# The experts' biases as three 16-bit products of split gates and split biases, one expert step later

## The chip, the cores and the metric

The kernel runs on the 8 cores of one Trainium2 chip. Every core does the same program on its own four of the 32 sequences; no core waits for another. The time is that of the slowest core, in device microseconds (us). Each core has TensorE (PE, matrix products into the PSUM banks), VectorE (DVE), ScalarE (ACT), GpSimd (POOL) and SyncE (SP, which issues the loads and stores). They run side by side, each through its own list of instructions in the order written, and wait for each other on semaphores.

## The reference

Two layers, each an attention over a context and a feed-forward part, on x of 32 x 128 x 128. The part that matters here is the last one, a mixture of 8 experts (T tokens, D = 128, H = 512, E = 8, two experts per token):

```
gates = softmax(x @ Wg + bg)                      # T x 8
g     = gates on the two largest, scaled to sum 1 # T x 8, zero elsewhere
h     = gelu(einsum('btd,edh->bteh', x, W1) + b1)
eo    = einsum('bteh,ehd->bted', h, W2) + b2      # b2: 8 x 128
x     = x + einsum('bte,bted->btd', g, eo)
```

The experts' biases b2 thus enter as one small product: g (tokens x 8) times b2 (8 x 128), added to the sum over the experts.

## The kernel before

Each core holds its tokens as 4 blocks of 128 columns, in two halves p = 0 and 1 of 256 columns. Up to about 84 us it does both attentions and the first feed-forward part; the first layer 1 of an expert is already among the last attention work. Then comes the experts' loop: 16 steps s, step s being half s // 8 and expert s % 8. No planner orders it; the order is written out by hand, on each engine apart.

The large products are done in 16 bits: a factor in 32 bits is split into an upper half (rounded to 16 bits) and a lower half (the rest), and `split_mm` (L631) makes three 16-bit products of them, upper times upper, upper times lower, lower times upper. Weights are scaled by 256 before they are split, and the scale is taken out later.

One step s, by engine:

- PE (loop in the function of the tensor block): layer 1 of step s+2 (L632 to L634: 4 chunks of 3 products, 256 columns), then in some steps an extra, then layer 2 of step s (L676 to L678: 24 products of 128 columns). Layer 2 of step s waits for both halves of the hidden tile of step s and for the combine of step s-2, whose bank it takes over.
- ACT: four gelus of step s out of PSUM (L961), then the upper half of that hidden tile (L975).
- DVE: the lower half of the hidden tile of step s+2 (`split_h`, L1259), then `combine(s)` (L1275: the result of layer 2, two blocks, times the gate, added to the accumulator), then extras.
- GpSimd: the splits of the experts' weights, w1 and w2 (L305 to L337); they are done for all but the last two experts before the loop. Ahead of the last ones GpSimd waits for the gates (`d_gate`).

The extras that the change touches, for half p: PE turns the gates of the half into PSUM bank 6, 8 rows x 256 columns (`turn_gates`, L700, PE's steps 1 and 9). ACT copies them to `gT` with the scale 256 (`copy_gates`, L952, ACT's steps 3 and 11). PE multiplies them with b2 in 32 bits, two blocks (`expert_biases`, L707), in its steps 2 and 10 between layer 1 and layer 2. DVE adds the result from PSUM to the accumulator (`add_expert_biases`, L1281) after the combine in its steps 3 and 10. b2 is loaded by SP last of all loads, 4 KB (L271). The gates carry a factor 1/256 in the kernel, which undoes the scale of w2; the scale 256 of `copy_gates` undoes that for the biases.

Of the kernel before, what the change touches and what calls it, by code (L numbers as in the profile page):

```python
# [18 lines left out]
F16 = mybir.dt.float16  # L19
I32 = mybir.dt.int32  # L20
U32 = mybir.dt.uint32
ALU = mybir.AluOpType
ACT = mybir.ActivationFunctionType
# [3 lines left out]
P = 128  # L27
B = 32
J = B // CORES
N = J * P  # L30
# [3 lines left out]
JP = J // 2  # L34
HALF = N // 2
# [5 lines left out]
E, HID = 8, 512  # L41
# [3 lines left out]
WKVSCALE = 256  # L45
W1SCALE = 256
W2SCALE = 256
SCALE_A = P ** -0.5
SCALE_C = DH ** -0.5

# [29 lines left out]
def build(nc, t, out):  # L80
    with ExitStack() as ctx:
        def sb(name, shape, dt=F32):
            return ctx.enter_context(nc.sbuf_tensor(name, shape, dt))
# [4 lines left out]
        def blk(a, j, n=1):  # L88
            return a[:, P * j:P * (j + n)]
# [7 lines left out]
        b2e = sb("b2e_sb", [E, P])  # L97
# [82 lines left out]
        g12 = sb("g12", [P, 2, J])  # L180
        gm = sb("gm", [P, 2, J, E])
        gw = sb("gw", [P, J, E])
        gT = sb("gT", [E, N])
        acc = vA

        ps = ctx.enter_context(nc.psum_tensor("ps", [P, 8, N], F32))
# [1 line left out]
        def bank(b):  # L188
            return ps[:, b, :]

        def pair(a, p):
            return a[:, HALF * p:HALF * (p + 1)]
# [10 lines left out]
        L1, L2, GT, LOGITS, TURN_D = (0, 1, 2, 3), (4, 5), 6, 7, (1, 7)  # L203


        ld_x, ld_ctx, ld_wa, ld_wa2, ld_rows, ld_cols, ld_b2e, ld_wk, ld_wv, ld_wq, ld_wo = map(sem, (
            "ld_x", "ld_ctx", "ld_wa", "ld_wa2", "ld_rows", "ld_cols", "ld_b2e", "ld_wk", "ld_wv", "ld_wq", "ld_wo"))
# [21 lines left out]
        e_hi, e_split, d_hi, d_lo, d_x32, d_lg, d_lgs, d_gap, d_tanh, d_gate, d_gt, d_gtc, d_b2, d_b2a = map(sem, (  # L229
            "e_hi", "e_split", "d_hi", "d_lo", "d_x32", "d_lg", "d_lgs", "d_gap", "d_tanh", "d_gate", "d_gt", "d_gtc", "d_b2",  # L230
            "d_b2a"))
        d_l1, d_g, d_hhi, d_hlo, d_l2, d_comb = map(sem, ("d_l1", "d_g", "d_hhi", "d_hlo", "d_l2", "d_comb"))

        def result(s, i):
# [45 lines left out]
        def _(pool):  # L280
            own = Own(pool, pool_own)
# [14 lines left out]
            def invert(n, p, scale=1.0, add=LN_EPS):  # L296

                s = slice(JP * p, JP * (p + 1))
                pool.wait_ge(var_d, 2 * (n - 1) + p + 1)
                own.did(pool.tensor_scalar(var[:, s], mv[:, s, 1], scale, add, ALU.mult, ALU.add))  # L300
                own.after()
                pool.tensor_tensor(rstd[:, s], var[:, s], power[:, :], ALU.pow).then_inc(rstd_d, 1)
# [4 lines left out]
            def scale_w2(e):  # L307
                return own.did(pool.tensor_scalar(w2raw[:, e, :], w2raw[:, e, :], float(W2SCALE), 0.0, ALU.mult, ALU.add))  # L308

# [37 lines left out]
            def go_on(steps, n):  # L347
                for _ in range(n):
                    next(steps, None)

            def add_bias(bias, normed, mark):

                pool.wait_ge(xn_ok, normed)
                xv = x[:, :].rearrange("p (j d) -> p j d", j=J)
                pool.tensor_tensor(xv, xv, bias.unsqueeze(1).to_broadcast([P, J, P]), ALU.add).then_inc(mark, 1)
# [28 lines left out]
            for u in range(2 * UNITS):  # L384
                if u == 4:
                    own.after(gated)
                    add_bias(boC[:, :], 3 * J, bias_c)

                if u == 12:
                    invert(NORM_D, 0)  # L390
                pool.wait_ge(c_rec, u + 1)
                pv = pr[:, u % 4, :].rearrange("p (a n) -> p a n", n=P)
                pool.tensor_tensor(pv, pv, prec[:, u % 4, :].unsqueeze(2).to_broadcast([P, 4, P]),  # L393
                                   ALU.mult).then_inc(c_norm, 1)
                if u <= 10:
                    go_on(rest, 1)
            pool.wait_ge(d_gate, 1)
            go_on(rest, 4)
            invert(NORM_D, 1)
# [6 lines left out]
        def _(pe):  # L406
# [75 lines left out]
            for j in range(J):  # L482
                ins = pe.matmul(blk(bank(VA), j), blk(ctxT, j), wvo[:, 0:P], start=True, stop=True)
# [33 lines left out]
            for p in range(2):  # L517
                pe.wait_ge(xT_ok, 3 + p)
                for b in ((SB_DVE, SB), (SB, SB_DVE))[p]:
                    ins = pe.matmul(ps[M * p:M * (p + 1), b, 0:HALF], win, pair(x32, p), start=True, stop=True)  # L520
# [3 lines left out]
            for h in range(PE_H):  # L524
# [3 lines left out]
                          stop=(h == PE_H - 1)).then_inc(b_mac, 1)  # L528
# [3 lines left out]
            for p in range(2):  # L532
                for i in range(JP):
                    ins = pe.matmul(blk(bank(OB[p]), i), blk(gB[M * p:M * (p + 1), :], i),
                                    rows[M * p:M * (p + 1), R_WOUT * P:(R_WOUT + 1) * P], start=True, stop=True)
# [100 lines left out]
            def layer1(s):  # L636
                p, e = divmod(s, E)
                pe.wait_ge(e_split, e + 1)
                if e == 0:

                    pe.wait_ge(d_lo, p + 1)
                if s == 0:

                    pe.wait_ge(c_exp, 2 * UNITS)
                for c in range(HC):
                    if s == 0 and L1[c] == TURN_D[0]:

                        pe.wait_ge(d_x32, 1)
                    if s >= 1:

                        pe.wait_ge(d_g, HC * (s - 1) + c + 1)
                    w = slice(P * c, P * (c + 1))
                    split_mm(bank(L1[c])[:, 0:HALF], w1hi[:, e, w], w1lo[:, e, w], pair(xhi, p), pair(xlo, p)).then_inc(d_l1, 1)
# [48 lines left out]

            def expert_biases(p):
                pe.wait_ge(d_gtc, p + 1)
                pe.wait_ge(ld_b2e, 16)
                for i in range(JP):
                    ins = pe.matmul(blk(bank(GT), i), blk(gT, JP * p + i), b2e[:, :], start=True, stop=True)  # L707
                ins.then_inc(d_b2, 1)

            def turn_d(p):  # L710
# [42 lines left out]
            for s in range(STEPS):  # L753
                if s + 2 < STEPS:
                    layer1(s + 2)
                if s == 1:
                    turn_gates(0)
                elif s == 2:
                    expert_biases(0)
                elif s == 4:  # L760
                    turn_d(1)
                elif s == 6:
                    logits(1)
                elif s == E + 1:
                    turn_gates(1)
                elif s == E + 2:
                    expert_biases(1)
                layer2(s)

# [2 lines left out]
        def _(act):  # L772
# [27 lines left out]
            def upper_w2(e):  # L800
                act.wait_ge(ld_e[e], 32)
                act.activation(w2hi[:, e, :], w2raw[:, e, :], ACT.Copy, scale=float(W2SCALE)).then_inc(e_hi, 1)

# [15 lines left out]
            def copy_sa(p):  # L819
                act.wait_ge(a_s, p + 1)  # L820
                act.activation(pair(sA, p), bank(SA[p])[:, 0:HALF], ACT.Copy, scale=SCALE_A).then_inc(a_sc, 1)

# [126 lines left out]

            def copy_gates(p):  # L950
                act.wait_ge(d_gt, p + 1)
                act.activation(pair(gT, p), bank(GT)[0:E, 0:HALF], ACT.Copy, scale=float(W2SCALE)).then_inc(d_gtc, 1)  # L952

            for s in range(STEPS):
                if s >= 3:
# [2 lines left out]
                for c in range(HC):  # L958
# [3 lines left out]
                                   scale=1.0 / W1SCALE, bias=cols[:, C_MB1 + k:C_MB1 + k + 1]).then_inc(d_g, 1)  # L962
# [20 lines left out]
        def _(dve):  # L983
            own = Own(dve, dve_own)
# [204 lines left out]
            def go_on(steps, n=1):  # L1189
                for _ in range(n):  # L1190
                    next(steps, None)
# [74 lines left out]
            def combine(s):  # L1266
# [5 lines left out]
                for i in range(JP):  # L1272
# [2 lines left out]
                    dve.scalar_tensor_tensor(blk(acc, j), result(s, i), gw[:, j, e:e + 1], blk(acc if e else x, j),  # L1275
                                             ALU.mult, ALU.add).then_inc(d_comb, 1)

            def add_expert_biases(p, s):
                dve.wait_ge(d_b2, p + 1)
                dve.wait_ge(d_comb, JP * (s + 1))  # L1280
                dve.tensor_tensor(pair(acc, p), pair(acc, p), bank(GT)[:, 0:HALF], ALU.add).then_inc(d_b2a, 1)  # L1281
                dve.wait_ge(d_b2a, p + 1)

            def bcast(a):
# [25 lines left out]
            def gates(p):  # L1310
                js = slice(JP * p, JP * (p + 1))
                dve.wait_ge(d_tanh, p + 1)
                for k in range(2):
                    sign = 0.5 / W2SCALE if k == 0 else -0.5 / W2SCALE
                    own.did(dve.tensor_scalar(g12[:, k, js], gt[:, js], sign, 0.5 / W2SCALE, ALU.mult, ALU.add))
                own.after()
# [11 lines left out]
            for s in range(STEPS):  # L1328
                last = s + 2 == STEPS - 1
                if s + 2 < STEPS and not last:  # L1330
                    split_h(s + 2)
                if s < 4:
                    go_on(steps, 1)
                combine(s)
                if last:
                    split_h(s + 2)
                if s < 3:
                    go_on(steps, 0)
                if s == 3:
                    add_expert_biases(0, s)  # L1340
                elif s == 4:
                    split_x(1)
                elif s == 5:
                    gap(1)
                elif s == E - 1:
                    gates(1)
                elif s == E + 2:
                    add_expert_biases(1, s)


# [52 lines left out]
```

## Time and profile before

| | |
|---|---|
| median of 3 runs | 131.8 us (131.71 to 131.95) |
| profiled execution | 132.03 us |
| its span, slowest core | 130.2 us (the cores 129.2 to 130.2) |
| PE busy | 121.3 us, 93%, 1164 instructions |
| ACT busy | 104.4 us, 80% |
| DVE busy | 92.6 us, 71% |
| GpSimd busy | 69.0 us, 53% |

The span runs from the first to the last instruction of the core; some time lies around it. Matmuls overlap in PE: a recorded 0.22 us of a product is from its start to its modelled end, and the next starts before that. What a product costs in a dense stream is therefore read from start to start. On the other engines too, records of neighbours overlap by a few hundredths.

### The profile page before, as it was taken

Reading aid. Unit: us, or ns where it says so; the run is one execution under the profiler, and the core shown is the slowest. Engines: PE = TensorE matmul, PEld = TensorE weight load, DVE = VectorE, ACT = ScalarE, POOL = GpSimd, SP = SyncE. Lnnn points to the kernel's source line nnn. Section 1 sums busy time; section 2 is a strip of 40 time slices with the busy share of each in tenths; the row PEclk is TensorE's granted clock in tenths of the full one; section 3 lists DMA queues with packets and bytes.
Section 4 is the critical chain, followed back from the end, with each engine's and each line's share of the span. In section 5 each row is a group of like instructions: output and inputs, shape, how many; then the busy total and the mean of one; then the engine's idle time right before and its main releaser. Section 6 shows DMA issues by size and latency. Waiting matters only on the chain.

```text
span 130.2 us, 3279 instructions; the slowest of 8 cores (129.2 to 130.2 us)
## 1 busy us (share of the span) xinstructions
PE 121.3 (93%) x1164; PEld 93.9 (72%) x1164; DVE 92.6 (71%) x283; ACT 104.4 (80%) x296; POOL 69.0 (53%) x86
## 2 busy tenths in 40 slices
PE   6987999899999989889999979999999999999992
PEld 2355644465356657768888859999899999989992
DVE  0757998297742788748668885579888896656783
ACT  4158977998678882997988997899899989989940
POOL 0019896799579997999897460069580000000000
DMA  4892077999600000000000000000000000100001
GB/s 127 150 336 110 4 176 252 332 284 338 235 0 0 3 5 0 0 0 8 0 3 5 0 0 0 5 0 0 5 0 0 8 0 0 45 3 0 5 0 40
DMA packets 4352, 8.07 MB, mean 62 GB/s; under 512 B 616, under 2 KB 1392, under 8 KB 4336
## 3 DMA queue, kind: packets, MB, share of 16 engines
q1 hardware_dynamic: 4336, 7.86, 20.2%
q8 instruction: 9, 0.15, 0.5%
q14 instruction: 7, 0.06, 0.2%
HBM read 7.60 MB, written 0.26 MB: 60 GB/s over the span
## 4 chain that ended last, share of the span: by engine, by line
PE 64%; POOL 11%; DVE 8%; ACT 7%; DMA 4%; issue 3%; SPq 1%; DVEq 0%; POOLq 0%; ACTq 0%
POOL pr L393 6%; PE ps L676 6%; PE ps L632 6%; PE ps L678 6%; PE ps L677 5%; PE ps L633 5%; PE ps L634 5%; PE ps L626 5%; DMA ctxT_sb<-ctxT 4%; PE ps L609 4%; PE ps L595 4%; PE ps L584 3%; PE ps L553 3%; DVE ps L1105 2%; POOL w1lo L331 2%
## 5 line engine op out<-in xcount | busy, mean ns | idle before, releaser
L903 ACT ACTIVATE pr<-ps,nmax 128x128 f32<-128x128 f32 x64 | 22.6, 375 | 5.6 <-DVE nmax L1149 5.6
L1259 DVE TENSOR_TENSOR kT<-kT 128x1024 f16<-128x1024 f32 x10 | 14.0, 1402 | 7.1 <-ACT kT L975 7.1
L393 POOL TENSOR_TENSOR pr<-pr,prec 128x512 f32<-128x512 f32 x16 | 16.6, 1040 | 4.1 <-DVE prec L1157 3.9
L961 ACT ACTIVATE kT<-ps,cols_sb 128x256 f32<-128x256 f32 x44 | 17.2, 472 | 1.7 <-PE ps L634 1.6
L632 PE MATMUL ps<-xhi,w1hi 128*128 128x256 f16 x64 | 17.4, 273 | 0.0
L633 PE MATMUL ps<-xlo,w1hi 128*128 128x256 f16 x64 | 17.4, 272 | 0.0
L634 PE MATMUL ps<-xhi,w1lo 128*128 128x256 f16 x64 | 17.4, 272 | 0.0
L676 PE MATMUL ps<-w2hi,kT 128*128 128x128 f16 x88 | 15.3, 219 | 0.1
L677 PE MATMUL ps<-w2lo,kT 128*128 128x128 f16 x88 | 15.3, 219 | 0.0
L678 PE MATMUL ps<-w2hi,kT 128*128 128x128 f16 x88 | 15.3, 219 | 0.0
L1149 DVE TENSOR_REDUCE nmax<-ps 128x4 f32<-128x512 f32 x16 | 10.8, 677 | 5.8 <-PE ps L584 5.8
L1164 DVE COPY pts<-ps 128x512 f32<-128x512 f32 x16 | 11.0, 685 | 5.0 <-PE ps L595 5.0
L903 ACT ACTIVATION_READ_ACCUMULATOR pr<-ps,nmax 128x1 f32 x64 | 13.7, 214 | 0.0
L595 PE MATMUL ps<-wa_sb,pr 128*128 128x128 f32 x64 | 10.2, 282 | 2.2 <-POOL pr L393 2.2
L975 ACT ACTIVATE kT<-kT 128x1024 f16<-128x1024 f32 x11 | 11.6, 1057 | 0.7
L337 POOL TENSOR_TENSOR w2lo<-w2raw,w2hi 128x512 f16<-128x512 f32 x8 | 11.2, 1403 | 0.0
L595 PEld LDWEIGHTS ps<-wa_sb,pr 128*128 128x128 f32 x64 | 7.0, 141 | 4.5 <-POOL pr L393 3.7
L308 POOL TENSOR_SCALAR w2raw<-w2raw 128x512 f32<-128x512 f32 x8 | 5.0, 619 | 9.5 <-DVE gw L1320 8.3
L331 POOL TENSOR_TENSOR w1lo<-w1raw,w1hi 128x512 f16<-128x512 f32 x8 | 9.3, 1157 | 0.4 <-DVE xn L1016 0.4
L584 PE MATMUL ps<-kT,qT 64*128 64x128 f32 x128 | 9.3, 285 | 0.0
L584 PEld LDWEIGHTS ps<-kT,qT 64*128 64x128 f32 x128 | 7.8, 187 | 1.8 <-issue 1.8
L676 PEld LDWEIGHTS ps<-w2hi,kT 128*128 128x128 f16 x88 | 8.7, 99 | 0.5 <-issue 0.3
(163 smaller groups left out, 334.8 us busy)
## 6 DMA issues: line engine op xcount, KB each, us to landing
w1raw<-w SPq DMA_DIRECT2D x8, 256.0 KB, 7.8
w2raw<-w SPq DMA_DIRECT2D x8, 256.0 KB, 9.0
wk_sb<-wk SPq DMA_DIRECT2D x1, 512.0 KB, 6.5
wv_sb<-wv SPq DMA_DIRECT2D x1, 512.0 KB, 7.9
wq_sb<-wq SPq DMA_DIRECT2D x1, 512.0 KB, 7.2
wo_sb<-wo SPq DMA_DIRECT2D x1, 512.0 KB, 10.1
wa_sb<-wa SPq DMA_DIRECT2D x2, 192.0 KB, 5.2
rows_sb<-rows SPq DMA_DIRECT2D x1, 320.0 KB, 6.9
```

The lines of the kernel that those rows point to most:

```text
L393: pool.tensor_tensor(pv, pv, prec[:, u % 4, :].unsqueeze(2).to_broadcast([P, 4, P]), ALU.mult).then_inc(c_norm, 1)
L584: ins = pe.matmul(blk(bank(2 * (n % 2) + e), a), qT[r, 4 * g + a, P * j:P * (j + 1)], kT[r, 4 * g + a, P * j:P * (j + 1)], start=True, sto ...
L595: ins = pe.transpose(blk(bank(PT[u % 2]), a), blk(pr[:, u % 4, :], a), ident)
L632: pe.matmul(dst, wh, ah, start=True, stop=False)
L633: pe.matmul(dst, wh, al, start=False, stop=False)
L634: return pe.matmul(dst, wl, ah, start=False, stop=True)
L676: pe.matmul(result(s, i), hh, w2hi[:, e, w], start=(c == 0), stop=False)
L677: pe.matmul(result(s, i), hh, w2lo[:, e, w], start=False, stop=False)
L678: ins = pe.matmul(result(s, i), hl, w2hi[:, e, w], start=False, stop=(c == HC - 1))
L903: ins = act.activation(blk(pr[:, u % 4, :], a), blk(bank(u % 4), a), ACT.Exp, scale=-1.0, bias=nmax[:, u % 4, a:a + 1], accum_out=psums[:, ...
L961: act.activation(hid[s % 3][:, c, :], bank(L1[c])[:, 0:HALF], ACT.Gelu, scale=1.0 / W1SCALE, bias=cols[:, C_MB1 + k:C_MB1 + k + 1]).then_i ...
L1259: dve.tensor_tensor(hlo[s % 3], hid[s % 3], hhi[s % 3], ALU.subtract).then_inc(d_hlo, 1)
```

## The change

The gates of a half are kept as an upper and a lower 16-bit half, `ghi` and `glo`, and so is b2, scaled by 256, as `b2hi` and `b2lo`. ACT's copy writes `ghi`. DVE makes `glo` from the same PSUM bank (`lower_gates`), at the end of its steps 2 and 10. GpSimd scales and splits b2 after its work on the attention and ahead of its wait for the gates. PE's `expert_biases` makes three 16-bit products per block instead of the 32-bit one, waits for `glo` and for the split of b2, and stands in PE's steps 3 and 11 instead of 2 and 10. DVE's add takes the scale out, and its second place moves from step 10 to step 11.

```
+        ghi = sb("ghi", [E, N], F16)
+        glo = sb("glo", [E, N], F16)
+        b2hi = sb("b2hi", [E, P], F16)
+        b2lo = sb("b2lo", [E, P], F16)
...
+            pool.wait_ge(ld_b2e, 16)
+            own.did(pool.tensor_scalar(b2e[:, :], b2e[:, :], float(B2SCALE), 0.0, ALU.mult, ALU.add))
+            own.after()
+            own.did(pool.tensor_scalar(b2hi[:, :], b2e[:, :], 1.0, 0.0, ALU.mult, ALU.add))
+            own.after()
+            pool.tensor_tensor(b2lo[:, :], b2e[:, :], b2hi[:, :], ALU.subtract).then_inc(b2_split, 1)
             pool.wait_ge(d_gate, 1)
...
             def expert_biases(p):
                 pe.wait_ge(d_gtc, p + 1)
-                pe.wait_ge(ld_b2e, 16)
+                pe.wait_ge(d_gtl, p + 1)
+                pe.wait_ge(b2_split, 1)
                 for i in range(JP):
-                    ins = pe.matmul(blk(bank(GT), i), blk(gT, JP * p + i), b2e[:, :], start=True, stop=True)
+                    j = JP * p + i
+                    ins = split_mm(blk(bank(GT), i), blk(ghi, j), blk(glo, j), b2hi[:, :], b2lo[:, :])
                 ins.then_inc(d_b2, 1)
...
                 if s == 1:
                     turn_gates(0)
-                elif s == 2:
+                elif s == 3:
                     expert_biases(0)
...
                 elif s == E + 1:
                     turn_gates(1)
-                elif s == E + 2:
+                elif s == E + 3:
                     expert_biases(1)
                 layer2(s)
...
-                act.activation(pair(gT, p), bank(GT)[0:E, 0:HALF], ACT.Copy, scale=float(W2SCALE)).then_inc(d_gtc, 1)
+                act.activation(pair(ghi, p), bank(GT)[0:E, 0:HALF], ACT.Copy, scale=float(W2SCALE)).then_inc(d_gtc, 1)
...
+            def lower_gates(p):
+                dve.wait_ge(d_gtc, p + 1)
+                dve.scalar_tensor_tensor(pair(glo, p), bank(GT)[0:E, 0:HALF], float(W2SCALE), pair(ghi, p), ALU.mult,
+                                         ALU.subtract).then_inc(d_gtl, 1)
+
             def add_expert_biases(p, s):
                 dve.wait_ge(d_b2, p + 1)
                 dve.wait_ge(d_comb, JP * (s + 1))
-                dve.tensor_tensor(pair(acc, p), pair(acc, p), bank(GT)[:, 0:HALF], ALU.add).then_inc(d_b2a, 1)
+                dve.scalar_tensor_tensor(pair(acc, p), bank(GT)[:, 0:HALF], 1.0 / B2SCALE, pair(acc, p), ALU.mult,
+                                         ALU.add).then_inc(d_b2a, 1)
...
                 combine(s)
...
+                if s == 2:
+                    lower_gates(0)
+                elif s == E + 2:
+                    lower_gates(1)
                 if s == 3:
                     add_expert_biases(0, s)
...
-                elif s == E + 2:
+                elif s == E + 3:
                     add_expert_biases(1, s)
```

## Rows read from the trace of the kernel before

**Rows 1.** The page: span, PE's busy time, DMA's busy tenths in 40 slices.
```profile
span 130.2 us, 3279 instructions; the slowest of 8 cores (129.2 to 130.2 us)
...
PE 121.3 (93%) x1164; PEld 93.9 (72%) x1164; DVE 92.6 (71%) x283; ACT 104.4 (80%) x296; POOL 69.0 (53%) x86
...
DMA  4892077999600000000000000000000000100001
```

**Rows 2.** Chain of waits: shares by engine; then start us, us, what.
```profile
PE 64%; POOL 11%; DVE 8%; ACT 7%; DMA 4%; issue 3%; SPq 1%; DVEq 0%; POOLq 0%; ACTq 0%
...
23.26 0.36 DVE xn L1016
23.66 0.59 PE ps L412 x2
```

**Rows 3.** Windows: length, busy PE, PEld, DVE, ACT, POOL, granted clock, DMA share, GB/s.
```profile
84.00:97.00 13.00, 13.00 (x165) 12.06 (x165) 11.24 (x22) 12.29 (x26) 9.93 (x9) 1.00 0.00 1
...
117.00:126.00 9.00, 9.00 (x131) 8.60 (x129) 6.62 (x13) 7.75 (x16) 0.00 (x0) 1.00 0.01 2
```

**Rows 4.** Timeline of PE, first instruction of blocks: start us, us, what, shapes.
```profile
90.56 0.27 PE L632 MATMUL ps<-xhi,w1hi 128*128 128x256 f16 x1
...
91.97 0.71 PE L707 MATMUL ps<-b2e_sb,gT 8*128 8x128 f32 x4
92.61 0.23 PE L676 MATMUL ps<-w2hi,vC 128*128 128x128 f16 x1
...
93.96 0.27 PE L632 MATMUL ps<-xhi,w1hi 128*128 128x256 f16 x1
...
95.27 0.22 PE L676 MATMUL ps<-w2hi,kT 128*128 128x128 f16 x1
...
113.43 0.27 PE L632 MATMUL ps<-xhi,w1hi 128*128 128x256 f16 x1
...
115.47 0.23 PE L676 MATMUL ps<-w2hi,kT 128*128 128x128 f16 x1
...
118.13 0.22 PE L676 MATMUL ps<-w2hi,vC 128*128 128x128 f16 x1
```

**Rows 5.** Timeline of DVE, splits and combines of steps 4/2 and 12/10.
```profile
94.11 2.07 DVE L1259 TENSOR_TENSOR kT<-kT 128x1024 f16<-128x1024 f32 x1 [0.32 <-ACT kT L975]
96.11 0.59 DVE L1275 SCALAR_TENSOR_TENSOR vA<-ps,gw,vA 128x128 f32<-128x128 f32 x2
...
117.04 1.23 DVE L1259 TENSOR_TENSOR kT<-kT 128x1024 f16<-128x1024 f32 x1 [1.37 <-ACT kT L975]
118.18 0.60 DVE L1275 SCALAR_TENSOR_TENSOR vA<-ps,gw,vA 128x128 f32<-128x128 f32 x2
```

**Rows 6.** Timeline of ACT: upper half of step 4, gelus of 5 and 12.
```profile
93.02 1.06 ACT L975 ACTIVATE kT<-kT 128x1024 f16<-128x1024 f32 x1
94.55 1.57 ACT L961 ACTIVATE vC<-ps,cols_sb 128x256 f32<-128x256 f32 x4 [0.47 <-PE ps L634]
...
114.29 1.57 ACT L961 ACTIVATE kT<-ps,cols_sb 128x256 f32<-128x256 f32 x4 [0.40 <-PE ps L634]
```

**Rows 7.** Timeline of GpSimd: the end of its wait, its last instruction.
```profile
85.68 0.62 POOL L308 TENSOR_SCALAR w2raw<-w2raw 128x512 f32<-128x512 f32 x1 [8.26 <-DVE gw L1320]
...
95.06 2.14 POOL L337 TENSOR_TENSOR w2lo<-w2raw,w2hi 128x512 f16<-128x512 f32 x1
```

**Rows 8.** Single lines of DVE: duration ns min/median/max, first and last start, shapes.
```profile
L1123 DVE SCALAR_TENSOR_TENSOR gB<-ps,ownB x1: 424/424/424, 31.2 to 31.2; 128x256 f32<-128x256 f32 x1
...
L1246 DVE TENSOR_TENSOR xlo<-ps,xhi x2: 414/414/415, 77.5 to 101.7; 128x256 f16<-128x256 f32 x2
...
L1281 DVE TENSOR_TENSOR vA<-vA,ps x2: 422/422/422, 99.1 to 118.9; 128x256 f32<-128x256 f32 x2
```

**Rows 9.** The load of b2 on SP's queue, columns as in rows 8.
```profile
L271 SPq DMA_DIRECT2D b2e_sb<-b2e x1: 808/808/808, 26.2 to 26.2; - x1
```

**Rows 10.** Waits of PE: total us, times, longest us.
```profile
PE ps L595 <- POOL pr L393: 2.2, 4, 0.8
```

More of the change, by code:

```diff
@@ L47 @@
 W2SCALE = 256
+B2SCALE = 256
 SCALE_A = P ** -0.5
@@ L182, in build @@
         gw = sb("gw", [P, J, E])
-        gT = sb("gT", [E, N])
+        ghi = sb("ghi", [E, N], F16)
+        glo = sb("glo", [E, N], F16)
+        b2hi = sb("b2hi", [E, P], F16)
+        b2lo = sb("b2lo", [E, P], F16)
         acc = vA
@@ L231, in build @@
             "d_b2a"))
+        d_gtl, b2_split = map(sem, ("d_gtl", "b2_split"))
         d_l1, d_g, d_hhi, d_hlo, d_l2, d_comb = map(sem, ("d_l1", "d_g", "d_hhi", "d_hlo", "d_l2", "d_comb"))
```

## The prediction

> **What bounds the kernel now.** I read the page first: a span of 130.2 us, TensorE (PE) busy for 93% of it [rows 1]. The profiled execution took 132.03 us, so 1.8 us lie around the span; it stands 0.23 above the median of 131.8. Next the chain of waits: 64% of it is PE's own work, no other engine has more than 11% [rows 2]. Then the windows over the experts' loop: PE 13.00 of 13.00 us busy, ScalarE (ACT) 12.29, VectorE (DVE) 11.24; from 117 to 126 us PE is again busy for 9.00 of 9.00, the granted clock 1.00 [rows 3]. So in this loop a wait or an instruction of PE goes into the time one to one, ACT is a close second, and DVE has the slack in sum. But a sum says nothing of *when* DVE is free, so I went through PE, DVE and ACT in order of time around the two places that the diff touches [rows 4 to 6].
>
> How a step runs: in step s PE does layer 1 of step s+2 (12 products, 93.96 to 95.27), then layer 2 of step s (24 products, 92.61 to 93.96, 1.35 us, 0.056 each) [rows 4]. DVE in its step s first splits the hidden tile of s+2, for which it needs ACT's upper half of s+2, and only then combines step s. DVE's step s therefore ends late: its combine of step 2 is at 96.11 to 96.70, when PE has long finished layer 2 of step 2 (93.96) and all of layer 1 of step 5 (95.27) [rows 4, 5].
>
> **The change, part by part.**
>
> *PE's bias products.* Old: 4 recorded 32-bit passes; with them layer 2 begins at 92.61. Without them it would begin when layer 1 ends: 90.56 plus the length of a layer 1 block (95.27 − 93.96 = 1.31) = 91.87. So the old products cost 0.74 us each time, twice [rows 4]. New: 6 products of 16 bits with 128 columns; nearest rows are layer 2's, 0.056 each, so 6 × 0.056 = 0.34. Bounds: nothing (they have 8 rows only) and the old 0.74. I take 0.34, being the same kind, width and number of passes per product. PE's work falls by 2 × 0.40 = 0.80 us.
>
> The Trainium skill ("TensorE: Matmul & The Clock Gate", section "Back-to-back issue gap") gives about 81 ns per matmul in a sustained stream of weight loads and 128-column products; the loop's own 0.056 disagrees, and the rows decide. By the page's figure six would be 0.49 (an estimate), and the sum 0.3 higher.
>
> *The new wait of PE, first pass.* The lower halves of the gates are made by DVE after its combine of step 2, and PE asks for them in its step 3, after layer 1 of step 5 and ahead of layer 2 of step 3. When does each get there?
> PE: in step 2 the old products are gone, so layer 1 of step 5 ends at 95.27 − 0.74 = 94.53. It waits for nothing new on the way.
> DVE: none of what precedes is moved by this. ACT's upper half of step 4 still runs from 93.02 to 94.08 [rows 6], since layer 1 of step 4 lies ahead of the removed products. DVE's split of step 4 starts at 94.11 and takes 2.07, against 1.23 for the same split at 117.04 [rows 5]: GpSimd's lower half of the last expert (95.06, 2.14 us) lies beside it [rows 7]. Then the two combines at 96.11. A combine pair gives way after 0.52 of its 0.60 (records overlap by some 0.08, as split and combine do: 94.11 + 2.07 = 96.18 against 96.11). So lower_gates starts at 96.63.
> Its cost: 256 columns, one operand in PSUM. Rows: 0.414 for the 16-bit subtraction of this shape, 0.424 for a scalar_tensor_tensor with a PSUM operand [rows 8]; bounds 0.41 and 0.60 (the combine pair); I take 0.42. It ends at 97.05. PE starts 0.04 after a DVE result (23.26 + 0.36 to 23.66 [rows 2]): 97.09.
> PE therefore stands from 94.53 to 97.09, 2.56 us, with layer 2 of step 3 and everything behind it queued. Then 0.34 of products: layer 2 of step 3 begins at 97.43 instead of 95.27: **+2.16 us**.
>
> *Second pass.* The same at DVE's step 10 and PE's step 11. The combine of step 10 is at 118.18 [rows 5], so lower_gates runs from 118.70 to 119.12, PE goes on at 119.16, and with 0.34 layer 2 of step 11 begins at 119.50 instead of 118.13 [rows 4]: **+1.37**, in the frame of the old trace; PE stands there from 117.40 (118.13 less the old products' 115.47 − 113.43 − 1.31 = 0.73) to 119.16, 1.76 us. GpSimd is done by then, so the split costs its plain 1.23. PE's phase against ACT can differ by the time it gets there: the first gelu of step 12 came 114.29 − 113.43 = 0.86 after its layer 1 began, that of step 5 94.55 − 93.96 = 0.59 [rows 4, 6]; without these 0.27 it is +1.1. I take the middle, **+1.25**.
>
> *Can the loop give it back?* No PE idle is left between or behind the two places [rows 3], ACT waits with PE while PE stands, and afterwards each step is again 1.31 + 1.35 = 2.66 of PE work. So the two delays add: 2.16 + 1.25 = 3.41.
>
> *Costed at nothing.* The add of the biases becomes a scalar_tensor_tensor: 0.424 against 0.422 [rows 8]; the second one moves by a step, to where DVE has 2.4 of 9.0 us free [rows 3]. ACT's copy of the gates only changes the type of its output. GpSimd's three new instructions on 8 × 128 cost between nothing and the 0.62 of a 128 × 512 one each, up to 1.9 us in all; they lie in the 8.26 us for which GpSimd waits before 85.68 [rows 7]. They now wait for the load of b2, issued at 26.2 [rows 9], and the transfers are over by slice 11, some 36 us [rows 1], while GpSimd gets there at 85.68 − 8.26 = 77.42. Behind them in GpSimd's queue is the split of the last two experts; without that cover up to 1.9 us would come ahead of work that starts at 85.68 and is first needed by layer 1 of step 6, behind 95.27.
>
> **Sum.** 132.03 + 3.41 = 135.44 for an execution like the profiled one; against the median, 131.8 + 3.4 = **135.2 us**. About 0.3 us (0.2%) is what a measurement of this kernel tells from no change.
>
> **Rivals.**
> (a) *No wait of PE (other side).* If lower_gates ended before 94.53 and 117.40, only the products would count: −0.80, 131.0 us. It decides where DVE's combine of step 2 ends ahead of PE's layer 1 of step 5. For it: DVE is busy only 11.24 of 13.00. Against: DVE would have to be 2.5 and 1.8 us earlier, while it starts the split within 0.03 of ACT's result (94.08 to 94.11) and works through; ACT itself follows PE. A later phase of PE could hide a part, not all. 5%, of which 1% ends within 0.2%.
> (b) *GpSimd does not collide with the split of step 4.* Then the split takes 1.23, lower_gates is 0.84 earlier, 134.4 us. For it: only a shift of some 1 us is needed. Against: GpSimd's last expert is started by DVE's normalization just before that same split, so both move together, and nothing before it is changed. 12%.
> (c) *PE's clock falls behind the stall.* In the rows the clock is 1.00 throughout [rows 3], and PE's longest wait on a release in the middle of the kernel is 0.8 us [rows 10]; 2.5 us is longer than that, so the trace can't exclude it. At 1.2 GHz instead of 2.4 a step of PE would cost 2.66 more; one such step takes the time to 137.9 us. 7%. The Trainium skill ("TensorE: Matmul & The Clock Gate", "The HAM clock gate") has an idle PE fall to the half clock and need sustained work to come back. No run here has yet shown it.
> (d) The forecast, two stalls of about 2.6 and 1.6 to 1.8 us: 76%.
>
> **How the numbers follow.** The forecast's own bounds: products from 0 to 0.74 (−0.68 to +0.80 for both), lower_gates at 0.60 (+0.36), second stall 1.1 to 1.37 (∓0.14). Not all at their end together, that is 134.4 to 136.4. With (b) inside and some room below, the range is 133.9 to 136.5; (c) and (a) stay outside, 12% with a few per cent of the forecast's tails. Faster 4%, same 1%, slower 95%.
>
> **What the changed profile would show.** PE with two gaps in the loop, ahead of the first 8-row products, ended by DVE's new line: 2.6 us near 94.5, 1.5 to 1.8 us some 23 us later; the new products at about 0.34 for six; DVE's new line at 0.42 right behind a combine; the split of step 4 still above 2 us; GpSimd's instructions before 80 us with nothing waiting for them; the rest of the loop at 2.66 per step, clock 1.00. The prediction is wrong if PE shows no gap there, if a gap is given back further down, or if the clock drops behind it.

## The result and the profile after

The changed kernel takes 138.33 us (138.19 to 138.6), the kernel before 131.88: a ratio of 1.0493 (95% interval 1.0473 to 1.0514), 6.45 us more, where 3.4 were forecast and 136.5 was the upper end. The direction and the two gaps of PE are as forecast; nearly half of the loss is something else. Of the runs below, two executions, of 146.4 and 151.61 us, had the cores 0 to 3 at a granted clock of only 0.82 to 0.91 and stand in no ratio. The first view that shows it is the list of the cores of the profiled execution (span, mean granted clock of TensorE); before, all cores stood at 0.999 or 1.000 and between 129.2 and 130.2 us.

```profile
core 0: 136.8 us, clock 0.975
core 1: 135.2 us, clock 0.987
core 2: 134.9 us, clock 0.987
core 3: 134.0 us, clock 1.000
core 4: 135.3 us, clock 0.987
core 5: 136.5 us, clock 0.975
core 6: 135.4 us, clock 0.987
core 7: 136.2 us, clock 0.975
```

All cores run the same list of instructions, and the spans sort by the clock: 134.0 at 1.000, 134.9 to 135.4 at 0.987, 136.2 to 136.8 at 0.975. In the three further executions the slowest core again stood at 0.975, with 136.4 to 136.6 us. So one core shows the waits alone, and core 0 the waits and what comes on top.

**The waits, on core 3** (clock 1.000). PE's timeline, the first instruction of each block (start us, length us, what, idle before it); the changed kernel's L643 to L645 are the three products of `split_mm`, L687 to L689 layer 2:

```profile
90.47 0.27 PE L643 MATMUL ps<-xhi,w1hi 128*128 128x256 f16 x1
...
93.12 0.27 PE L643 MATMUL ps<-xhi,w1hi 128*128 128x256 f16 x1
...
97.04 0.21 PE L643 MATMUL ps<-b2hi,ghi 8*128 8x128 f16 x1 [2.45 <-issue]
...
97.46 0.23 PE L687 MATMUL ps<-w2hi,kT 128*128 128x128 f16 x1
...
100.34 0.22 PE L687 MATMUL ps<-w2hi,kT 128*128 128x128 f16 x1
...
121.42 0.21 PE L643 MATMUL ps<-b2hi,ghi 8*128 8x128 f16 x1 [1.66 <-issue]
...
121.84 0.23 PE L687 MATMUL ps<-w2hi,vC 128*128 128x128 f16 x1
```

From layer 1 of step 4 to layer 2 of step 3 it is 97.46 − 90.47 = 6.99 us, against 95.27 − 90.56 = 4.71 before [rows 4]: +2.28. To layer 2 of step 11 it is 31.37 against 27.57: +3.80, so the second place adds 1.52. The profile names no releaser for the gaps ("issue"); DVE's timeline of the same core does:

```profile
94.02 2.07 DVE L1272 TENSOR_TENSOR kT<-kT 128x1024 f16<-128x1024 f32 x1 [0.32 <-ACT kT L988]
96.02 0.59 DVE L1288 SCALAR_TENSOR_TENSOR vA<-ps,gw,vA 128x128 f32<-128x128 f32 x2
96.54 0.40 DVE L1293 SCALAR_TENSOR_TENSOR glo<-ps,ghi 8x256 f16<-8x256 f32 x1
...
120.92 0.40 DVE L1293 SCALAR_TENSOR_TENSOR glo<-ps,ghi 8x256 f16<-8x256 f32 x1
```

The split of step 4 at 2.07, the combine pair, then the lower half of the gates until 96.94: [rows 5] with one instruction more, and PE goes on 0.10 after it.

**The clock, on core 0.** The same places in PE's timeline:

```profile
96.64 0.21 PE L643 MATMUL ps<-b2hi,ghi 8*128 8x128 f16 x1 [2.45 <-issue]
...
97.30 0.29 PE L687 MATMUL ps<-w2hi,kT 128*128 128x128 f16 x1
...
99.83 0.42 PE L643 MATMUL ps<-xhi,w1hi 128*128 128x256 f16 x1
...
101.52 0.22 PE L687 MATMUL ps<-w2hi,kT 128*128 128x128 f16 x1
```

The gap is the same to the hundredth. But behind it the 24 products of layer 2 take 99.83 − 97.30 = 2.53 us instead of 1.35: PE runs at 1.2 GHz instead of 2.4 for a while. The window from 97 to 98 us has the granted clock at half (the columns are named below):

```profile
97.00:98.00 1.00, 1.00 (x11) 0.81 (x9) 0.79 (x1) 0.00 (x0) 0.00 (x0) 0.50 0.00 0
```

From the first product of the biases to layer 2 of step 4 it is 4.88 us, on core 3 100.34 − 97.04 = 3.30: the fall costs **1.58 us**. The windows show it without any arithmetic (length, busy PE, PEld, DVE, ACT, POOL, each with its number of instructions, granted clock, DMA share, GB/s); here cores 3, 1, 0 and 5 in turn, first the stretch with the first gap, then that with the second:

```profile
94.00:104.00 10.00, 7.55 (x105) 6.90 (x103) 6.92 (x12) 6.94 (x16) 3.11 (x2) 1.00 0.00 0
118.00:130.00 12.00, 10.34 (x147) 9.42 (x143) 7.30 (x15) 8.83 (x17) 0.00 (x0) 1.00 0.00 1
...
94.00:104.00 10.00, 7.56 (x106) 6.94 (x104) 6.95 (x13) 6.92 (x15) 2.71 (x2) 1.00 0.00 0
118.00:130.00 12.00, 10.34 (x120) 8.95 (x118) 6.07 (x11) 8.51 (x16) 0.00 (x0) 0.86 0.01 1
...
94.00:104.00 10.00, 7.55 (x81) 6.89 (x80) 5.37 (x9) 5.44 (x12) 2.71 (x2) 0.83 0.00 0
118.00:130.00 12.00, 10.34 (x118) 8.96 (x117) 6.21 (x12) 8.52 (x18) 0.00 (x0) 0.86 0.01 2
...
94.00:104.00 10.00, 7.55 (x65) 6.45 (x64) 4.76 (x8) 4.82 (x10) 2.65 (x2) 0.66 0.00 0
118.00:130.00 12.00, 10.34 (x138) 9.46 (x136) 7.00 (x12) 9.37 (x20) 0.00 (x0) 1.00 0.01 2
```

The busy times of PE are alike; the number of instructions that fit and the clock are not. Core 3 has no fall, core 1 one behind the second gap, core 0 one behind each. The second on core 0, from its first bias product at 122.60 to layer 1 of step 15 at 128.68, is 6.08 against 121.42 to 125.84, 4.42, on core 3: 1.66. Core 5 stands at 0.975 as core 0 does, but has only one fall, behind the first gap, and it lasts about twice as long: from its first bias product at 96.58 to that of the second place at 123.90 it is 27.32, against 24.38 on core 3, so 2.94 us. In this execution the clock fell behind the first gap on four of the eight cores and behind the second on five.

The sum for core 0: 3.80 of waits + 1.58 + 1.66 = 7.04; its span went from 129.8 to 136.8. (Core 3's went up by 4.7, not 3.8, because its loop also began 0.8 later than in the execution before; such starts differ from core to core.)

What else was to be seen: GpSimd's three new instructions, its timeline on core 3:

```profile
77.30 0.29 POOL L403 TENSOR_SCALAR b2e_sb<-b2e_sb 8x128 f32<-8x128 f32 x1
77.67 0.29 POOL L405 TENSOR_SCALAR b2hi<-b2e_sb 8x128 f16<-8x128 f32 x1
78.04 0.42 POOL L407 TENSOR_TENSOR b2lo<-b2e_sb,b2hi 8x128 f16<-8x128 f32 x1
85.59 0.62 POOL L313 TENSOR_SCALAR w2raw<-w2raw 128x512 f32<-128x512 f32 x1 [7.13 <-DVE gw L1339]
```

They take 1.16 us out of a wait that was 8.26 [rows 7] and is still 7.13: nothing waits for them.

### The profile page after: what moved, and what is told of

The parts are those of the page before. It is cut to its first block, busy times and chain, and to the rows that moved or that the text cites. A ratio compares the mean times of both kernels' runs of the same rounds, so it can differ in the third digit from the quotient of the medians.

```text
span 136.8 us, 3292 instructions; the slowest of 8 cores (134.0 to 136.8 us)
## 1 busy us (share of the span) xinstructions
PE 123.4 (90%) x1168; PEld 95.8 (70%) x1168; DVE 93.5 (68%) x285; ACT 104.8 (77%) x296; POOL 69.9 (51%) x89
## 4 chain that ended last, share of the span: by engine, by line
PE 63%; POOL 11%; DVE 8%; ACT 6%; issue 6%; DMA 4%; SPq 1%; DVEq 0%; POOLq 0%; ACTq 0%
PE ps L643 6%; PE ps L687 6%; POOL pr L398 6%; PE ps L645 6%; PE ps L644 6%; PE ps L688 6%; PE ps L689 6%; PE ps L637 4%; DMA ctxT_sb<-ctxT 4%; PE ps L620 4%; PE ps L606 4%; PE ps L595 3%; PE ps L564 3%; DVE ps L1118 2%; POOL w1lo L336 2%
## 5 line engine op out<-in xcount | busy, mean ns | idle before, releaser
L643 PE MATMUL ps<-xhi,w1hi 128*128 128x256 f16 x64 | 18.2, 284 | 0.0
L644 PE MATMUL ps<-xlo,w1hi 128*128 128x256 f16 x64 | 18.1, 283 | 0.0
L645 PE MATMUL ps<-xhi,w1lo 128*128 128x256 f16 x64 | 18.0, 282 | 0.0
L687 PE MATMUL ps<-w2hi,kT 128*128 128x128 f16 x88 | 16.5, 228 | 0.1
L688 PE MATMUL ps<-w2lo,kT 128*128 128x128 f16 x88 | 16.5, 228 | 0.0
L689 PE MATMUL ps<-w2hi,kT 128*128 128x128 f16 x88 | 16.4, 228 | 0.0
L1288 DVE SCALAR_TENSOR_TENSOR vA<-ps,gw,vA 128x128 f32<-128x128 f32 x28 | 8.6, 344 | 4.0 <-PE ps L689 3.9
L974 ACT ACTIVATE vC<-ps,cols_sb 128x256 f32<-128x256 f32 x20 | 8.1, 473 | 3.1 <-PE ps L645 2.9
L687 PEld LDWEIGHTS ps<-w2hi,kT 128*128 128x128 f16 x88 | 9.1, 104 | 0.6 <-issue 0.5
L1272 DVE TENSOR_TENSOR vC<-vC 128x1024 f16<-128x1024 f32 x5 | 6.7, 1330 | 4.0 <-ACT vC L988 4.0
```

The lines of the kernel that those rows point to most:

```text
L643: pe.matmul(dst, wh, ah, start=True, stop=False)
L644: pe.matmul(dst, wh, al, start=False, stop=False)
L645: return pe.matmul(dst, wl, ah, start=False, stop=True)
L687: pe.matmul(result(s, i), hh, w2hi[:, e, w], start=(c == 0), stop=False)
L688: pe.matmul(result(s, i), hh, w2lo[:, e, w], start=False, stop=False)
L689: ins = pe.matmul(result(s, i), hl, w2hi[:, e, w], start=False, stop=(c == HC - 1))
```

## The experiments

The theory after this result: one DVE instruction at the end of a step makes PE stand twice (3.8 us), and PE's standing lets its clock fall, 1.6 us each time and twice on the slowest core. The rivals: the clock falls because of the new 16-bit products of 8 rows, not of the idle time; or the products themselves cost more than 32-bit ones.

**One instruction moved: `lower_gates` at the head of DVE's step.**

```
                 last = s + 2 == STEPS - 1
+                if s == 2:
+                    lower_gates(0)
+                elif s == E + 2:
+                    lower_gates(1)
...
-                if s == 2:
-                    lower_gates(0)
-                elif s == E + 2:
-                    lower_gates(1)
```

> The changed kernel with lower_gates at the head of DVE's steps 2 and 10, ahead of the split, instead of at their end. Theory (PE's wait for DVE's program order, and the clock that falls behind it): DVE makes the lower half about 2.5 us earlier, PE finds it ready, no gap, clock 1.00 on all cores; what is left of the change is the products, 0.42 us for six as the changed kernel's trace shows against 0.74, twice: 131.9 - 0.64 = 131.2 us. Rival (the 16-bit products of 8 rows, or something else that the change adds, let the clock fall): the gaps go (3.8 us) but the clock is still below 1.00, about 134.4 us.

Measured: 131.65 us, ratio 0.9983 (0.9970 to 0.9996), all cores at 0.999 or 1.000. Everything of the change is still there, 6.7 us are gone. PE's timeline shows no gap ahead of the products:

```profile
93.12 0.27 PE L643 MATMUL ps<-xhi,w1hi 128*128 128x256 f16 x1
...
94.52 0.22 PE L643 MATMUL ps<-b2hi,ghi 8*128 8x128 f16 x1
...
94.96 0.23 PE L687 MATMUL ps<-w2hi,kT 128*128 128x128 f16 x1
```

So the place in DVE's order is the whole loss, and the products don't lower the clock. The gain is smaller than expected, 0.2 instead of 0.6: a layer 1 block is 1.31, so the products cost 94.96 − 93.12 − 1.31 = 0.53, not 0.42; behind a wait the 0.1 that PE needs ahead of the first one had been hidden.

**PE kept at work in its wait.**

```
             def expert_biases(p):
+                if p == 1:
+                    pe.wait_ge(d_x32, 2)
+                for _ in range((21, 14)[p]):
+                    pe.matmul(bank(LOGITS)[:, HALF:N], w1hi[:, 0, 0:P], pair(xhi, p), start=True, stop=True)
                 pe.wait_ge(d_gtc, p + 1)
```

> The changed kernel with products that nobody reads put into PE's list ahead of its wait: 21 of layer 1's kind (0.109 us each, 2.3 us) in step 3 and 14 (1.5 us) in step 11, so that PE works while DVE gets ready. Theory (two prices, the stall and the clock): the order of the real work and so the stall in time stays, 3.8 us, but PE is not idle, the clock stays at 1.00 and all cores agree: 131.9 + 3.8 = 135.7 us. Rival (the clock falls for another reason than the idle PE, or the cores differ for another reason than the clock): 138.3 us and clocks of 0.975 to 0.987 as in the changed kernel.

Measured: 135.58 (the profiled execution), 136.39 and 137.52 us, ratio 1.0379 (1.0340 to 1.0419), with every core at 1.000 in all three. Only the first is what the theory says. The page of that execution (span; granted clock in 40 slices, 9 is 90% or more):

```profile
span 133.8 us, 3362 instructions; the slowest of 8 cores (133.2 to 133.8 us)
...
PEclk9999999999999999999999999999999999999999
```

The other two have the same spans (slowest core 133.9 and 134.0) and more time around them; why, I can't say, and I compare spans. On the slowest core the first bias products start at 96.88 and layer 2 of step 3 at 97.30, 6.99 after layer 1 of step 4 (90.31) as on core 3 above: the wait in time is untouched, work in it keeps the clock up, and the slowest span is 3.6 above that of before. (The added wait on `d_x32` lies ahead of the second fill; layer 2 of step 11 comes 31.36 after layer 1 of step 4, against 31.37 on core 3 above, so it costs nothing.) That separates the two prices: about 3.6 to 3.8 for the waits, the rest for the clock.

**The wait alone, in the kernel before.**

```
+            def lower_gates(p):
+                dve.wait_ge(d_gtc, p + 1)
+                dve.scalar_tensor_tensor(pair(glo, p), bank(GT)[0:E, 0:HALF], float(W2SCALE), pair(gT, p), ALU.mult,
+                                         ALU.subtract).then_inc(d_gtl, 1)
...
             def expert_biases(p):
                 pe.wait_ge(d_gtc, p + 1)
+                pe.wait_ge(d_gtl, p + 1)
...
-                elif s == 2:
+                elif s == 3:
                     expert_biases(0)
```

(and the same in step 11; the products stay in 32 bits.)

> The kernel before with the wait and the later step alone: 32-bit products as before, in steps 3 and 11, waiting for a DVE instruction of lower_gates' shape in the same place as in the changed kernel (its output is not used); nothing is split, GpSimd has nothing new. Theory (wait and clock): gaps of about 2.45 and 1.66 us, the clock falls behind them, and the products cost 0.74 instead of 0.42 twice: 138.3 + 0.6 = 138.9 us. Rival (the 16-bit products carry the loss): no more than the stalls, 136.3 us at a clock of 1.00, or less.

Measured: 139.11 us, ratio 1.0550 (1.0531 to 1.0568), clocks of 0.975 to 0.987 on the cores. The same gap stands ahead of the 32-bit products:

```profile
96.39 0.87 PE L710 MATMUL ps<-b2e_sb,gT 8*128 8x128 f32 x4 [2.45 <-issue]
97.20 0.29 PE L678 MATMUL ps<-w2hi,kT 128*128 128x128 f16 x1
```

No 16-bit bias product is in this kernel, and it is slower than the changed one. Both rivals fall.

**The 16-bit products in the old steps.** PE's steps 2 and 10 and DVE's second add as before, `lower_gates` at the end of DVE's steps 0 and 8:

```
-                if s == 2:
+                if s == 0:
                     lower_gates(0)
-                elif s == E + 2:
+                elif s == E:
                     lower_gates(1)
...
-                elif s == 3:
+                elif s == 2:
                     expert_biases(0)
```

> The changed kernel with the 16-bit products in the old steps 2 and 10 of PE, lower_gates at the end of DVE's steps 0 and 8, and the second add in DVE's step 10 as before: the products of 16 bits without the later step. Theory: ACT's copy of the upper half ends at 90.56 and DVE is free at 91.26 of the old trace, so the lower half is there at about 91.7, PE asks for it at 91.87: no gap or one of a few hundredths, clock 1.00, 131.2 us. Rival (the 16-bit products cost more than their 0.42): 131.9 us or more.

Measured: 131.46 us, ratio 0.9964 (0.9950 to 0.9978): faster than both kernels, by 0.4 us and not 0.7. PE's timeline, second place:

```profile
112.63 0.27 PE L643 MATMUL ps<-xhi,w1hi 128*128 128x256 f16 x1
...
114.04 0.22 PE L643 MATMUL ps<-b2hi,ghi 8*128 8x128 f16 x1
...
114.47 0.23 PE L687 MATMUL ps<-w2hi,kT 128*128 128x128 f16 x1
```

114.47 − 112.63 − 1.31 = 0.53 again, against the old 0.73 to 0.74: 0.2 per place, 0.4 in all. This is what the split products are worth without the later step.

**What a product costs by itself.** The kernel above with `for i in (0, 1, 0, 1)`, each of the six products issued twice.

> The kernel with 16-bit products in the old steps, each of the six products issued twice (the second time writes the same result): what a product costs by itself. If its price is the 0.056 of layer 2's stream and the rest of the 0.53 us from layer 1's end to layer 2's start is paid once per block, PE's block grows by 0.33, the time by 0.7 to 132.1 us. Rival (each product costs 0.53 / 6 = 0.09): it grows by 0.53, the time by 1.1 to 132.5 us.

Measured: 132.29 us, ratio 1.0013 (0.9990 to 1.0036) to the kernel before, where the kernel with six had 0.9964: 0.0049, or 0.65 us. One of the ten executions took 134.54, with core 6 at 0.987 and 2 to 3 us longer than the others; the traced execution has no gap of PE in the loop on any core, so why that core's clock fell stays open. PE's timeline, second place:

```profile
113.97 0.27 PE L643 MATMUL ps<-xhi,w1hi 128*128 128x256 f16 x1
...
115.37 0.23 PE L643 MATMUL ps<-b2hi,ghi 8*128 8x128 f16 x1
...
116.14 0.23 PE L687 MATMUL ps<-w2hi,kT 128*128 128x128 f16 x1
```

Twelve take 0.77 to layer 2's start, six took 0.43: 0.34 for six, 0.056 each, as in layer 2's stream. The other 0.19 are paid once: 0.10 ahead of the first product (115.37 − 113.97 − 1.31 = 0.09 here) and some 0.09 behind the last.

**A shorter gap: `lower_gates` between split and combine.** The same call ahead of `combine(s)` instead of behind it, in DVE's steps 2 and 10.

> The changed kernel with lower_gates between the split and the combine of DVE's steps 2 and 10, 0.52 us earlier. Theory: the gaps shrink from 2.45 and 1.66 to 1.93 and 1.14 us, so 1.0 us less of stall. If the clock still falls behind both gaps on some core: 137.3 us. If gaps of this length leave the clock at 1.00: 131.9 + 2.6 = 134.5 us. Rival (the loss does not follow the gaps): 138.3 us.

Measured: 136.06 us, ratio 1.0307 (1.0290 to 1.0324), between the two figures expected. PE's timeline:

```profile
96.39 0.21 PE L643 MATMUL ps<-b2hi,ghi 8*128 8x128 f16 x1 [1.94 <-issue]
...
121.79 0.21 PE L643 MATMUL ps<-b2hi,ghi 8*128 8x128 f16 x1 [1.14 <-issue]
```

Behind the first the clock fell on three of the eight cores of the profiled execution (0.83 between 94 and 104 us), behind the second, of 1.14 us, on none (1.00 between 114 and 129 us on all). 131.9 + 2.6 of waits + one fall of 1.6 = 136.1.

**GpSimd away from the split.** `pool.wait_ge(d_hlo, 5)` ahead of the last expert's two lower halves.

> The changed kernel with GpSimd's two lower halves of the last expert made to wait until DVE's split of step 4 is done, so that they no longer lie beside it (they are needed by layer 1 of step 7, some 5 us later). Theory: the split takes 1.23 instead of 2.07 us, lower_gates comes 0.84 earlier, the first gap is 1.6 instead of 2.45: 137.5 us if the clock falls as before, 135.9 if it no longer falls behind the first gap. Rival (the split is long for another reason, or the gap does not follow it): 138.3 us.

Measured: 136.40 us, ratio 1.0341 (1.0316 to 1.0366). On core 3, DVE's timeline, and then GpSimd's and PE's first bias product:

```profile
93.58 1.23 DVE L1274 TENSOR_TENSOR kT<-kT 128x1024 f16<-128x1024 f32 x1 [0.32 <-ACT kT L990]
...
96.19 2.05 DVE L1274 TENSOR_TENSOR vC<-vC 128x1024 f16<-128x1024 f32 x1 [0.54 <-ACT vC L990]
...
94.89 1.15 POOL L336 TENSOR_TENSOR w1lo<-w1raw,w1hi 128x512 f16<-128x512 f32 x1 [1.44 <-DVE kT L1274]
...
95.75 0.21 PE L645 MATMUL ps<-b2hi,ghi 8*128 8x128 f16 x1 [1.59 <-issue]
```

The split of step 4 is back at 1.23 (the collision has moved to that of step 5, which takes 2.05 now). From layer 1 of step 5 (92.68) to the first product it is 3.07 instead of 97.04 − 93.12 = 3.92, 0.85 less: the price of the collision that the prediction put at 0.84. The time went down by more, 1.9 us, since the clock now falls less often: behind the shorter gap, of 1.58 to 1.60 us, it fell to half on two cores of the profiled execution, 3 and 4, behind the second, of 1.66, on two others, 5 and 7, and no core there had two falls to half. How often a gap of a given length lets it fall stays open; the same gap did and did not on neighbouring cores.

**The second gap alone.** `lower_gates(0)` at the head of step 2, `lower_gates(1)` at the end of step 10.

> The changed kernel with lower_gates at the head of step 2 (no gap there) and at the end of step 10 as changed. Theory: only the second gap stays, 1.66 us; stall +1.5, the first products -0.2, and one fall of the clock of 1.6 on the slowest core: 131.9 + 2.9 = 134.8 us, clocks 0.987 or 1.00, none below. If a gap of 1.66 us alone leaves the clock up: 133.2 us at 1.00.

Measured: 135.18 us, ratio 1.0251 (1.0225 to 1.0278). Read on cores 0 to 3, whose clock is 1.00 up to the gap (1.66 us here too): 131.0, 131.3 and 130.8 us without a fall, 133.0 on core 3 with one. A gap of 1.66 us is enough by itself. Without a fall it costs the 1.3 that 1.52 − 0.21 say: on core 0 from layer 1 of step 4 to layer 2 of step 13 it is 34.18, against 32.86 on core 3 of the kernel before. On cores 4 to 7 there is another dip, ahead of the gap; core 4, columns as in the windows above:

```profile
94.00:95.00 1.00, 1.00 (x11) 0.68 (x10) 1.00 (x1) 1.00 (x4) 1.00 (x2) 0.81 0.00 0
```

PE is at work all the while and the clock comes back by 99 us, so this is not the fall behind a gap. It stands in the traces of this run, of the one with GpSimd held off (cores 6 and 7) and of the doubled products (cores 4 and 5), and some executions of the kernel before, taken beside them, have two cores at 0.992 to 0.993 too. What causes it stays open; on core 4 the same stretch takes 34.82 instead of 34.18 us, 0.64 more.

## Why the prediction was wrong

- *The two gaps.* Right in place, cause and order. First: +2.28 for 2.16; second: +1.52 for 1.25. The terms that were short: the products and what follows them until layer 2, 0.42 for 0.34 at both places; PE's start after DVE's result, 0.10 for 0.04, for which a row of another stage had served [rows 2]; and at the second place the discount of 0.12 for PE's phase against ACT, which did not come. The lower half itself was 0.40 for 0.42, and DVE got there as forecast (to 0.03 us).
- *PE's products.* 0.056 each was right; that nothing is paid around them was not. The block costs 0.53 from layer 1's end to layer 2's start, not 0.34, and so the gain that is left without a gap is 0.2 per place, not 0.4. The Trainium skill's figure ("TensorE: Matmul & The Clock Gate", section "Back-to-back issue gap"), some 81 ns per product, came to an estimate of 0.49 and lay nearer to the block; but the doubled products show 56 ns each, and the difference is paid once per block.
- *Rival (c), the clock: this is the step that failed.* It was seen, given 7%, and kept out of the range. The prediction says itself that the trace of before can't exclude it: the clock of 1.00 there [rows 3] goes with waits of PE of at most 0.8 us in the middle of the kernel [rows 10], so no row bore on a gap of 2.5. Still the forecast, at full clock, got 76%, and a fall was counted as one, of 2.66. The runs showed falls behind both gaps: 1.58 + 1.66 = 3.24 on core 0, and a single long one of 2.94 on core 5. And the time is that of the slowest of eight cores: each core had its own chance of a fall, twice, and in all four executions of the changed kernel the slowest core stood at 0.975. The Trainium skill ("TensorE: Matmul & The Clock Gate", section "The HAM clock gate") has an idle PE fall to the half clock. The traces agree with that on some cores and not on others: 0.50 on core 0 behind a gap of 2.45 us, 1.00 on core 3 behind the same gap. What decides which core falls is not shown. With the measured falls of core 0 the forecast would have been 131.8 + 3.4 + 3.2 = 138.4. That it meets 138.33 so closely is luck: the waits were 3.8, not 3.4, and core 0's span before was 0.4 below the slowest core's.
- *Rival (a), no wait.* It did not come about by itself; it came about by moving DVE's one instruction ahead of the split, and then gave 131.65.
- *Rival (b), GpSimd's collision.* It stayed, as forecast, at 2.07; removed, it was worth 0.85 of the gap. But the instruction that the split ran into is the lower half of w1, under way from 93.95 to 95.10 in the trace of before; the one of w2 that the prediction names began at 95.06, inside the split, and was itself the long one.
- *Costed at nothing.* GpSimd's three instructions, the later add (0.42 to 0.43) and ACT's copy (0.36) cost nothing.

## What to carry to other kernels

Where a full engine gets a new wait, look up where in its releaser's order the releasing instruction stands: an engine that is a quarter idle can still be 2.5 us late, and at the head of the same step, two instructions earlier, the instruction costs nothing. A wait on TensorE has two prices, the stall and the clock behind it; the trace of a kernel without gaps is no evidence that the clock stays. On eight cores the time takes the worst draw, so what strikes one core by chance is to be counted as if it struck.

## What the runs showed of the hardware

- TensorE's granted clock fell from 2.4 to 1.2 GHz behind idle stretches of 1.59, 1.66, 1.94 and 2.45 us on some cores and not on others, in one execution and with the same instructions; behind one of 1.14 us it fell on none of eight. A fall cost about 1.6 us, and once, on core 5 of the changed kernel, 2.94.
- Products of 8 rows in 16 bits went at 0.056 us each, no faster than those of 128 rows; going from layer 1's products to them and on to layer 2's cost some 0.19 us more.
- A dip to 0.81 of the full clock, on some cores, is another thing: in the run with the second gap alone it came without a gap, with PE at work throughout (0.81 on core 4 from 94 to 95 us). Executions of the kernel before with two cores at 0.992 may have had the same; their traces are not kept.
- Where DVE's split and GpSimd's lower halves met, the one that began second was the long one. Before, the split began at 94.11, during the half of w1 (93.95, 1.15 us), and took 2.07; the half of w2 began during that split and took 2.14. With GpSimd held off, the split of step 4 took 1.23 and both halves 1.15; then the split of step 5 began during the half of w2 (96.00, on core 3) and took 2.05. DVE's combine, which reads PSUM, kept its 0.60 in both.
